# Variances, centring, dense products and router of a one-block vision transformer as passes of rounded halves

### What is the reference?

```python
def block(x):                                    # 64 images, 112 x 112 x 3
    xs = concatenate([x, four shifted copies])   # 15 channels
    y = conv(xs, conv_w, stride=16) + conv_b     # (64, 49, 128)
    y = layernorm(y, eps=1e-3) * gamma + beta
    h = y @ dense_w + dense_b
    xn = rms_norm(layernorm(h))                  # 8 heads of 64
    q, k, v = split(xn @ w_qkv)
    q, k = rope(q), rope(k)
    h = h + softmax(q k^T / 8) v @ w_out
    f = layernorm(h, eps=1e-5)
    p = softmax(f @ Wg)                          # 8 experts
    top_p = top_2(p) / sum(top_2(p))
    out = 0
    for i in range(2):                           # every expert, for both weights
        a = gelu((f * top_p[i]) @ W1 + b1)
        out = out + sum_over_experts(a @ W2 + b2)
    return h + out
```

### What does the change do?

For groups 2 to 7 the inputs of the two variances and of the dense products are split into a high half, rounded by ACT, and a low half, the rest, subtracted by POOL (the first variance's square) or DVE (the others). PE then takes two passes for a variance and three for each dense product, on operands of type float32r. The same is done for the centring and the variance of the feed-forward's norm for all groups but the last, and the router takes three float16 passes on halves that exist already. The halves of the constant matrices are made once by POOL, those of the router's weights by ACT and DVE. The norm chain gets a step more (the first variance is a slot after the eviction), the pieces of the convolution move to earlier slots, the router of a group comes two or three slots later, and some pieces take other places in the slots; with that the last router pieces move behind the 34 slots.

```diff
-            EVICT, DENSE, NORM, SPLIT = range(4)
-            NORM_AT = [(), (0, 1, 2, 2), (3, 4, 5, 5)] + [(4 * c - 6, 4 * c - 5, 4 * c - 4, 4 * c - 3) for c in range(3, GROUPS)]
+            WHOLE = 2
+            EVICT, FIRST, DENSE, NORM, SPLIT = range(5)
+            NORM_AT = [(), (-1, 0, 1, 2, 2), (2, 3, 4, 5, 5)]
+            NORM_AT += [(4 * c - 7, 4 * c - 6, 4 * c - 5, 4 * c - 4, 4 * c - 3) for c in range(3, GROUPS)]
...
         def router(pe, a, bank):
-            pe.wait_ge(ffn_x_done, a + 1)
+            pe.wait_ge(f_lo_done, a + 1)
...
-                mm = pe.matmul(psum[0:QT, bank, 8 * t:8 * t + 8], ffn_x[:, a % 2, t:T:4], wg_sb[:, :], start=True, stop=True)
+                to = psum[0:QT, bank, 8 * t:8 * t + 8]
+                pe.matmul(to, f_halves[:, a, 0, t:T:4], wg_hi[:, :], start=True, stop=False)
+                pe.matmul(to, f_halves[:, a, 1, t:T:4], wg_hi[:, :], start=False, stop=False)
+                mm = pe.matmul(to, f_halves[:, a, 0, t:T:4], wg_lo[:, :], start=False, stop=True)
...
# ACT: leave_conv; high_y_normed, leave_dense, high_h and square_h alike
+                    if g >= WHOLE:
+                        act.wait_ge(y_out, 2 * g + 1)
+                        nc.scalar.activation(norm_hi[:, :], square[:, :], ACT.Copy).then_inc(square_hi_done, 1)
...
# DVE: low_y_normed; low_square2, low_h and low_square3 alike; POOL: low_square
+                def low_y_normed(g):
+                    dve.wait_ge(y_normed_hi_done, g - WHOLE + 1)
+                    nc.vector.tensor_tensor(norm_lo[:, :], y_normed[:, :], norm_hi[:, :].bitcast(F32), ALU.subtract).then_inc(y_normed_lo_done, 1)
...
# PE: variance1; variance2, variance3 and centre_h alike
-                    pe.matmul(in_s, ones_mean[:, :], square[:, :], start=True, stop=True).then_inc(var1_done, 1)
+                    if g < WHOLE:
+                        pe.wait_ge(y_out, 2 * g + 1)
+                        pe.matmul(in_s, ones_mean[:, :], square[:, :], start=True, stop=True).then_inc(var1_done, 1)
+                    else:
+                        pe.wait_ge(square_lo_done, g - WHOLE + 1)
+                        pe.matmul(in_s, ones_r[:, :], norm_hi[:, :], start=True, stop=False)
+                        pe.matmul(in_s, ones_r[:, :], norm_lo[:, :], start=False, stop=True).then_inc(var1_done, 1)
...
# PE: dense, for groups from 2 on
+                        pe.wait_ge(y_normed_lo_done, g - WHOLE + 1)
+                        pe.matmul(in_r, dense_c_hi[:, :], norm_hi[:, :], start=True, stop=False)
+                        pe.matmul(in_r, dense_c_hi[:, :], norm_lo[:, :], start=False, stop=False)
+                        pe.matmul(in_r, dense_c_lo[:, :], norm_hi[:, :], start=False, stop=True).then_inc(dense_done, 1)
+                        pe.matmul(in_s, dense_g_hi[:, :], norm_hi[:, :], start=True, stop=False)
+                        pe.matmul(in_s, dense_g_hi[:, :], norm_lo[:, :], start=False, stop=False)
+                        pe.matmul(in_s, dense_g_lo[:, :], norm_hi[:, :], start=False, stop=True).then_inc(dense_done, 1)
...
# PE: the slot (between is the first piece of the convolution in odd slots after the fourth)
                     if pair(n - 1):
                         scores(n - 1)
-                    for c in norm_groups(n, EVICT):
+                    for c in norm_groups(n, FIRST):
                         variance1(c)
-                    for c in norm_groups(n, DENSE):
-                        variance2(c)
+                    for c, i in between:
+                        conv(c, i)
                     if j == 0 and group(a):
                         project_out(a, 3)
-                    if j == 1 and group(a):
-                        variance3(a)
                     if pair(n - 2):
                         weigh(n - 2)
                     if pair(n - 1):
                         logits(n - 1)
+                    for c in norm_groups(n, DENSE):
+                        variance2(c)
                     if pair(n + 2) and n > 2:
                         values(n + 2)
-                    for c in norm_groups(n, EVICT):
+                    if j == 1 and group(a):
+                        variance3(a)
+                    if j == 0 and group(g - 3):
+                        router(pe, g - 3, S)
+                    for c, i in chunks[len(between):]:
+                        conv(c, i)
+                    for c in norm_groups(n, FIRST):
                         dense(c)
...
# PE, behind the slots
                 up(pe, 0, 2)
+                router(pe, LAST - 1, S)
                 variance3(LAST)
...
# DVE, behind the slots
+                norm_ffn(LAST - 1)
                 add_residual(LAST)
+                router_weights(dve, LAST - 2)
+                router_top(dve, LAST - 1, S)
                 dve.wait_ge(scales_in, 16)
                 scale(dve, 0, 0, scaled)
-                router_weights(dve, LAST - 1)
                 scale(dve, 0, 1, scaled)
                 scale(dve, 0, 2, scaled)
                 norm_ffn(LAST)
                 scale(dve, 0, 3, scaled)
+                router_weights(dve, LAST - 1)
```

More of the change, by code:

```diff
@@ L122, in vit_tower @@
         ratio_done = sem("ratio_done")
+        h1_done = sem("h1_done")
+        log3_done = sem("log3_done")
         ffn_x = sb("ffn_x", [128, 2, T])
         wg_sb = sb("wg_sb", [128, EXPERTS])
+        wg_hi = sb("wg_hi", [128, EXPERTS], F16)
+        wg_lo = sb("wg_lo", [128, EXPERTS], F16)
         top = sb("top", [QT, 4, 8])
@@ L151, in vit_tower @@
         wo_sb = sb("wo_sb", [128, PAIRS, D], F32, two)
+        ones_r = sb("ones_r", [128, 128], F32R, two)
+        centre_r = sb("centre_r", [128, 128], F32R, two)
+        dense_g_hi = sb("dense_g_hi", [128, D], F32R, two)
+        dense_g_lo = sb("dense_g_lo", [128, D], F32R, two)
+        dense_c_hi = sb("dense_c_hi", [128, D], F32R, two)
+        dense_c_lo = sb("dense_c_lo", [128, D], F32R, two)
+        norm_hi = sb("norm_hi", [128, T], F32R, two)
+        norm_lo = sb("norm_lo", [128, T], F32R, two)
+        h_hi = sb("h_hi", [128, T], F32R, two)
+        h_lo = sb("h_lo", [128, T], F32R, two)
         heads_r = sb("heads_r", [128, 128], F32R, two)
@@ L194, in router_ratio @@
             act.wait_ge(small_done, 4 * a + 1)
-            nc.scalar.activation(ratio[:, :], gap[:, :], ACT.Exp).then_inc(ratio_done, 1)
+            nc.scalar.activation(ratio[:, :], gap[:, :], ACT.Exp, scale=1.0 / W1_SCALE).then_inc(ratio_done, 1)
         def high_f(act, a):
@@ L254, in vit_tower @@
             conv_done = sem("conv_done")
+            rounded_ready = sem("rounded_ready")
+            wg_hi_done = sem("wg_hi_done")
+            wg_lo_done = sem("wg_lo_done")
+            square_hi_done = sem("square_hi_done")
+            square_lo_done = sem("square_lo_done")
+            y_normed_hi_done = sem("y_normed_hi_done")
+            y_normed_lo_done = sem("y_normed_lo_done")
+            square2_hi_done = sem("square2_hi_done")
+            square2_lo_done = sem("square2_lo_done")
+            h_hi_done = sem("h_hi_done")
+            h_lo_done = sem("h_lo_done")
+            square3_hi_done = sem("square3_hi_done")
+            square3_lo_done = sem("square3_lo_done")
             y_out = sem("y_out")
@@ L338, in ffn_group @@
                 return g - 1 if j == 3 else g - 2
[L341 to L345 removed]
+            WHOLE = 2
+            EVICT, FIRST, DENSE, NORM, SPLIT = range(5)
+            NORM_AT = [(), (-1, 0, 1, 2, 2), (2, 3, 4, 5, 5)]
+            NORM_AT += [(4 * c - 7, 4 * c - 6, 4 * c - 5, 4 * c - 4, 4 * c - 3) for c in range(3, GROUPS)]
+            CONV_AT = [(), (), (0, 0, 1, 1, 1, 1, 1, 1), (2, 3, 3, 3, 4, 4, 4, 4)]
+            CONV_AT += [(4 * c - 11, 4 * c - 11, 4 * c - 11, 4 * c - 10, 4 * c - 10, 4 * c - 9, 4 * c - 8, 4 * c - 8) for c in range(4, GROUPS)]
+            LOAD_AT = [(), (), (), (1, 2, 2, 3), (4, 4, 5, 5)]
+            LOAD_AT += [(4 * c - 14, 4 * c - 13, 4 * c - 12, 4 * c - 11) for c in range(5, GROUPS)]
             STEPS = SLOTS + 2
@@ L417, in _ @@
                         load_w1(g + 1)
[L418 to L421, removed]
+                    if j == 3 and group(g - 3):
+                        weights_out(sp, g - 3)
+                    if j == 0 and group(g - 4):
+                        scales_back(sp, g - 4)
                     if n >= SLOTS - W2_PARTS:
                         load_w2(n - SLOTS + W2_PARTS)
+                scales_back(sp, LAST - 3)
+                weights_out(sp, LAST - 2)
                 scales_back(sp, LAST - 2)
@@ L449, in leave_conv, with high_y_normed @@
                     nc.scalar.activation(y[:, :], in_y, ACT.Identity, bias=conv_bc[:, 0:1]).then_inc(y_out, 1)
+                    if g >= WHOLE:
+                        act.wait_ge(y_out, 2 * g + 1)
+                        nc.scalar.activation(norm_hi[:, :], square[:, :], ACT.Copy).then_inc(square_hi_done, 1)
+                def high_y_normed(g):
```

(138 more changed lines are left out.)

21 lines of the change are left out of this document (13 added, 8 removed).

### What did one profiled run look like?

One profiled execution on the slowest core, in us unless ns is written; L12 is line 12 of the kernel. 1 busy time (PEld: TensorE's weight loads), 2 busy tenths in 40 slices (PEclk: granted clock), 3 DMA queues, 4 the chain that ended last, 5 costly groups with the idle time before them and its releaser, 6 DMA issues. The chain is left out here.

```text
span 631.2 us, 15608 instructions
## 1 busy us (share of the span) xinstructions
PE 573.8 (91%) x5959; PEld 344.8 (55%) x5959; DVE 495.2 (78%) x750; ACT 430.0 (68%) x678; POOL 439.7 (70%) x440
## 2 busy tenths in 40 slices
PE   0777989999999998889879899999999999999997
PEld 0334556666666655556545555656555565655554
DVE  4445676777778776767457999999999999999996
ACT  0144665666566565545359889888898988889895
POOL 0005664666656657657418999989898998989896
PEclk9999999999999999987788999999999999999999
DMA  8842443334344313332200100000000000000000
GB/s 201 239 118 87 125 119 101 108 91 127 110 118 117 103 58 96 104 107 92 71 27 0 27 14 1 2 13 2 13 2 14 2 1 13 3 13 1 13 2 13
DMA packets 22327, 38.87 MB, mean 62 GB/s; under 512 B 5132, under 2 KB 14476, under 8 KB 22252
## 3 DMA queue, kind: packets, MB, share of 16 engines
q1 hardware_dynamic: 20848, 34.41, 18.7%
q10 hardware_dynamic: 1404, 3.46, 2.1%
HBM read 23.38 MB, written 1.63 MB: 40 GB/s over the span
## 5 line engine op out<-in xcount | busy, mean ns | idle before, releaser
L1240 POOL TENSOR_TENSOR hidden<-act_out 128x392 f32<-128x392 f32 x256 | 269.0, 1072 | 20.6 <-ACT act_out L1197 14.3
L1197 ACT ACTIVATE act_out<-arena,vec 128x784 f32<-128x784 f32 x256 | 236.8, 944 | 35.2 <-DVE arena L174 18.1
L174 DVE TENSOR_TENSOR arena<-psum,scales 128x784 f32<-128x784 f32 x256 | 243.1, 968 | 14.3 <-PE psum L170 8.9
L1114 PE MATMUL psum<-hidden,arena 128*128 128x392 f32 x384 | 158.6, 496 | 1.0 <-POOL hidden L1240 1.0
L792 POOL TENSOR_TENSOR k_sum<-straight,turned 128x392 f32<-128x392 f32 x32 | 33.5, 1048 | 85.7 <-DMA turned<-crossed 85.7
L168 PE MATMUL psum<-f_halves,w_hi 128*128 128x392 f16 x256 | 85.5, 334 | 2.6 <-PEq L212 2.5
L170 PE MATMUL psum<-f_halves,w_lo 128*128 128x392 f16 x256 | 84.8, 331 | 0.0
L169 PE MATMUL psum<-f_halves,w_hi 128*128 128x392 f16 x256 | 84.8, 331 | 0.0
L1114 PEld LDWEIGHTS psum<-hidden,arena 128*128 128x128 f32 x384 | 68.7, 191 | 15.1 <-POOL hidden L1240 1.6
L832 PE MATMUL psum<-arena 120*128 120x392 f32 x128 | 52.2, 540 | 17.5 <-DMA arena<-in_patches 17.5
L792 POOL TENSOR_TENSOR q_sum<-straight,turned 128x392 f32<-128x392 f32 x32 | 35.5, 1109 | 25.2 <-DMA turned<-crossed 25.1
(11 more groups left out here) (139 smaller groups left out, 1179.6 us busy)
## 6 DMA issues: line engine op xcount, KB each, us to landing
turned<-crossed SPq DMA_DIRECT2D x128, 98.0 KB, 2.3
arena<-in_patches SPq DMA_DIRECT2D x30, 367.5 KB, 4.3
arena<-in_w SPq DMA_DIRECT2D x16, 256.0 KB, 4.1
scales<-weight_rows SPq DMA_DIRECT2D x8, 392.0 KB, 4.0
out<-result SPq DMA_DIRECT2D x8, 196.0 KB, 1.9
shifts<-in_shifted_w SPq DMA_DIRECT2D x2, 600.0 KB, 10.5
shifts<-in_shifted_w ACTq DMA_DIRECT2D x2, 600.0 KB, 10.9
qkv_raw<-in_w_qkv ACTq DMA_DIRECT2D x1, 768.0 KB, 19.6
```

What stands on the lines that cost most here:

```text
L174: nc.vector.tensor_tensor(to[:, c % DEPTH, :].rearrange("p (i t) -> p i t", i=2), psum[:, c % DEPTH, 0:T].unsqueeze(1).broadcast_to([128, ...
L1114: pe.matmul(to, w2_sb[:, c, :], hidden[:, c % HIDDEN, :], start=(c == 0), stop=False).then_inc(down_done, 1)
L1197: nc.scalar.activation(act_out[:, c % DEPTH, :], scaled[:, c % DEPTH, :], ACT.Gelu, bias=vec[:, V_B1 + c:V_B1 + c + 1]).then_inc(gelu_done, 1)
L1240: nc.gpsimd.tensor_tensor(hidden[:, c % HIDDEN, :], act_out[:, c % DEPTH, 0:T], act_out[:, c % DEPTH, T:2 * T], ALU.add).then_inc(hidden_d ...
```

### What were the times without the change?

| what | value |
|---|---|
| median of 3 runs | 631.45 us (628.84 to 631.87) |
| the profiled execution's own time | 632.98 us |
| its span in the profile | 631.2 us |
| PE, DVE, ACT, POOL busy over the span | 91%, 78%, 68%, 70% |
| ACT `x_hi<-normed`, 128x392 from SBUF (L489) | 531 ns each |
| DVE `hidden_lo<-hidden,hidden_hi`, 128x392 float32, a high half subtracted (L1155) | 733 ns each |
| POOL `k_lo<-k_sum,k_hi`, the same subtraction (L796) | 1,075 ns each |

### What was predicted before the run?

Attention was taken as bound by PE where the change acts: 6 x 0.7 + 4 x 1.3 = 9.4 us saved, less some waits and 2 to 3 us at the feed-forward switch, net about 5 us: 626.5 us, between 618 and 637.

### What happened to the run time?

Run time went up by 1.4%.

The changed kernel takes 639.59 us (median of 4 runs, 638.72 to 640.75) against 630.14 us for the kernel before beside it: 1.36% slower, ratio 1.0136 with a 95% interval of 1.0094 to 1.0177. The profiled execution took 638.72 us, its span is 636.9 us; before they were 632.98 and 631.2 us. The two profiles differ by 5.7 us only, since the execution profiled before took longer, at 632.98 us, than each of the four timed beside the changed kernel (at most 631.87 us).

What follows compares the result with a forecast made beforehand.

Steps and rivals of the forecast that it cites:

- a window at 110 to 140 us: Middle of attention: PE busy 29.68 of 30 us, taken as the limit where the change acts.
- the whole forecast gain: Whole kernel: about 5 us net, from 9.4 us of PE savings less waits and a charge at the feed-forward switch.
- the prediction's prices: PE savings per token group: 0.7 us before attention, 1.3 us before the feed-forward, about 2.0 us together.
- The variances: Norms on PE: two float32r passes at 0.50 us replace a 0.76 us float32 product, saving about 0.26 us each.
- The dense products: Norm before attention: six passes at 1.22 us against some 1.45 us for two products, 0.2 us saved.
- the centring: Norm before the feed-forward: two float32r passes, 0.50 us, saving about 0.26 us of PE.
- the router: Before the feed-forward: twelve float16 passes estimated at half of 1.60 us.
- the loss to waits: Attention groups: DVE near 27 of 33 us, so some of PE's gain is lost to waits in its order.
- The end of attention: Late attention: PE busy 26.39 of 30 us at clock 0.77, so work taken from PE comes back mostly as waiting.
- the switch: Switch to the feed-forward: DVE's first scaling stands behind group 6's norm, halves and router; charged 2 to 3 us.
- The strongest way to the other side: DVE and ACT hold up slots, PE's clock falls earlier, late router added: about 638 us; slower by over 0.5%: 0.23.

### Why was the prediction wrong?

**The main cause: four pieces of convolution moved out of a place where they covered a wait.** The prediction was 626.5 us, faster; the kernel took 639.59 us, 1.36% slower. The change moves the last four pieces of group 2's convolution from slot 2 to slot 1 of the attention pipeline. That move alone, one line in the kernel before, made it 1.01% slower (ratio 1.0101, 1.0049 to 1.0153) and lengthened slots 1 to 3 from 8.2, 8.9 and 9.0 us to 12.7, 9.6 and 13.0 us, as the whole change does (13.4, 8.9 and 12.9 us). It works in three steps. Slot 1 gets 2.6 us more work (four pieces of some 0.66 us), and at a granted clock of 0.87 some 3.5 us of it run at the lower level. Slot 2 gets no shorter, since its end waits for the low half of x of group 1: PE idles 2.9 us there in the kernel with the move, 2.0 us in the changed one. Then TensorE's granted clock falls to 0.58 to 0.60 of full in slot 3, whose own work is unchanged in the kernel with the move, and which becomes 4 us longer. With four matmuls added to the changed kernel to fill the wait in slot 2, slot 3 ran at full clock and took 9.1 us; the cost of slot 3 is thus shown to be the clock's. What makes the clock fall is not shown: with that wait filled it fell a slot later, slot 4 took 12.4 us at 0.72 instead of 8.4 us, and the kernel stayed at ratio 1.0124 (1.0041 to 1.0207). The Trainium skill says of this clock, in "TensorE: Matmul & The Clock Gate", section "What's actually happening", that "the default state is throttled, and activity releases the throttle". The traces agree in slot 3, which the activity added in slot 2 lifted from 0.60 to 1.00; the sentence does not account for slot 4, where the clock fell although PE had been busy 8.32 of the 9.14 us of slot 3.

**The failed step: the move of the convolution's pieces was put at nothing.** The prediction took PE for saturated wherever the change acts, by a window at 110 to 140 us, and added up shorter pieces. It had no term for the move of the convolution's pieces, though slots 0 to 3 come before the pipeline is full: in slot 1 PE was busy 5.97 of 8.17 us. Those slots lost 7.9 us, from 33.4 to 41.3 us, where the whole forecast gain was 5 us.

**PE's saving was 5.2 us where the prediction's prices give 7.4 us.** For the groups that fall into slots 4 to 20 the prediction's prices (nine first and second variances, four dense, four centrings, three third variances, three routers) come to 7.4 us; by the starts in the traces PE spent 22.9 us on them before and 17.7 us after. The variances saved more than the 0.26 us taken, 0.3 to 0.4 us each. The dense products saved 0.1 us on average and not 0.2 us, the centring nothing (0.66 us both ways), and the router 0.35 us instead of 0.8 us: twelve small passes start 0.09 us apart, about 1.1 us for four products that took 1.46 us from start to start before. The prediction had halved 1.60 us, which is the duration of those products and not the time to the next start.

**Of what PE saved, little reached the slots.** Slots 4 to 20 shortened by 1.9 of the 5.2 us. They hold one more piece of the convolution than before, some 0.7 us, and PE stood idle 2.0 us longer in them (5.8 against 3.7 us). Its waits there grew, as these two answers of the waits view show for the same slots, before and after:

```profile
PE psum L920 <- issue: 1.5, 3, 0.8
PE psum L873 <- DVE v_lo L694: 0.8, 1, 0.8
PE psum L914 <- POOL neg_max L807: 0.7, 2, 0.4
PE psum L856 <- ACT residual L461: 0.5, 1, 0.5
```

```profile
PE psum L1011 <- DVE v_lo L782: 2.9, 5, 1.1
PE psum L1042 <- ACT q_hi L546: 1.8, 3, 0.9
PE psum L1052 <- POOL neg_max L919: 0.7, 2, 0.4
```

PE now waits for DVE's low half of the values (v_lo) and ACT's rounding of q, so the order of these engines took over as the limit in places. That is the loss to waits that the prediction had foreseen. It is not the cause of the slowdown: slots 4 to 20 still gained, and with the halves of the two variances and the dense products taken away again, and three of each group's five roundings with them, the kernel was at ratio 1.0159 (1.0105 to 1.0213), no faster.

**The end of attention paid more, and the switch cost less, than forecast.** From slot 21 to the start of slot 31 the change gains 2.8 us, where the prediction gave nothing because PE idles there. The halves of the two variances and the dense products are not what earns it: the changed kernel with these in float32 takes 76.9 us there, the changed kernel 76.4 us and the kernel before 79.1 us. Slot 21 alone is 3.6 us shorter; three pieces of the convolution, some 2 us, have moved out of it to earlier slots. What else plays a part was not tried. The switch to the feed-forward was charged 2 to 3 us; it grew by 1.2 us, and the kernel before with only the pieces moved shows 34.4 us there too, so that much is within what traces differ by.

**The strongest way to the other side** was put at 638 us, with PE's clock falling earlier than before. The clock did, in the first slots, and the time is near; the reason given, DVE and ACT holding up the slots with the late router added, was not the one, so that 638 us came near by luck.

**Open.** With the first slots put back as before, the rest of the change still measured 1.0065 (1.0029 to 1.0100), and not below 1. In that trace slots 0 to 3 take 1.6 us more than before and slot 4 1.9 us more, which uses up the 1.9 us that slots 5 to 20 gain. Slot 0 starts 2.0 us later, but its start lies anywhere from 44.2 to 49.2 us in the traces of these kernels. The mean granted clock is on record for every execution: 0.967 to 0.973 in these ten and 0.964 to 0.971 in the four of the changed kernel, against 0.975 to 0.989 in eighteen of the nineteen of the kernel before beside these ten, and 0.963 in the other one. So the clock is still lower with the first slots put back; what lowers it there is not settled.

### What carries over to other kernels?

Before moving work to an earlier place in a software pipeline, look at what it covers where it stands: a piece that fills a wait can be free there and cost its full time elsewhere. Price the first slots by their own rows; a saturated window from the middle says nothing about the fill. When PE idles for a few us, look at the granted clock of the next slot as well as at the wait itself, since the second loss can be nearly as large as the first.

### What did the runs show of the hardware that was not expected?

The clock stayed at its lower level for about 10 us of slot 3 while PE was busy 12.38 of 12.94 us. The idle stretches ahead of it were short, 2.8 us in slot 1 and 2.0 us in slot 2 the longest, with matmuls between them. And four matmuls whose result nobody reads put the lower clock off by a slot: slot 3 went from 0.60 to 1.00 and slot 4 from 1.00 to 0.72, with idle stretches of at most about 0.8 us in slots 2 and 3.
